# Masked scores in the probabilities' bank, queries four units ahead, and a pair swap by VectorE shuffle, in a fused attention and gated-FFN kernel

## The diff under test

The mask-and-maximum operation writes the masked scores to the probability bank, and the exponential works in place there; the next scores into a score bank wait for the maximum in place of the exponential, and the wait for the low half moves from the exponential to the maximum. q32 has four buffers in place of two, and queries are computed four units ahead. The rotary rows are swapped by a VectorE shuffle at the end of a step, in place of two DMAs. GpSimd does the previous query's subtraction between a query's multiplications and its addition. The absorbed weights of a head pair move to an earlier step, and Mh and Ml take the place of xTl. PT and the weight loads are placed anew accordingly.

```diff
CONSTS = 8
 LAG = 6
+AHEAD = 4
 NPT = 4
...
     pair, uu, qt = it * GP + s // 16, (s % 16) // 4, s % 4
     out = []
-    if qt == 2 and UPI * it + s // 4 + 3 < NU:
-        out.append(("q", UPI * it + s // 4 + 3))
-    if uu == 0 and qt == 3 and pair + 1 < NP:
-        out.append(("A", pair + 1))
+    if it == 0 and s == 0:
+        out.append(("q", AHEAD - 1))
+    if qt == 2 and UPI * it + s // 4 + AHEAD < NU:
+        out.append(("q", UPI * it + s // 4 + AHEAD))
+    if it == 0 and s == 1:
+        out.append(("A", 1))
+    if uu == 3 and qt == 1 and pair + 2 < NP:
+        out.append(("A", pair + 2))
     if s % 8 == 2 and OPI * it + s // 8 >= 2:
...
         QWh = [sb(f"QWh{i}", [P, 2, HP, P], f32r) for i in range(2)]
         QWl = [sb(f"QWl{i}", [P, 2, HP, P], f32r) for i in range(2)]
-        q32 = [sb(f"q32_{i}", [P, S]) for i in range(2)]
+        q32 = [sb(f"q32_{i}", [P, S]) for i in range(4)]
         qs = [sb(f"qs{i}", [P, S]) for i in range(2)]
...
         s_hi = sem("filler_high")
         s_wrh, s_wr = sem("rope_weights_high"), sem("rope_weights_split")
-        s_sw = [sem(f"q_swapped{i}") for i in range(2)]
+        s_sw = sem("q_swapped")
         s_qc, s_qv, s_qa, s_qh, s_ql = sem("q_copied"), sem("q_sin"), sem("q_roped"), sem("q_high"), sem("q_low")
...
         start_ctx.close()
...
+        PT = [sb(f"probsT{i}", [P, UB, P], f16) for i in range(2)]
         qh = [sb(f"qh{i}", [P, S], f32r) for i in range(4)]
...
         osb = [sb(f"osb{i}", [P, NQ, P]) for i in range(2)]
         OTh, OTl = sb("OTh", [P, GP, B * S], f32r), sb("OTl", [P, GP, B * S], f32r)
-        Mh, Ml = sb("Mh", [P, GP, D], f32r), sb("Ml", [P, GP, D], f32r)
-        PT = [sb(f"probsT{i}", [P, UB, P], f16) for i in range(NPT)]
+        Mh, Ml = (xTl[:, i, :].rearrange("p (g d) -> p g d", g=GP) for i in range(2))
+        PT += [sb(f"probsT{i}", [P, UB, P], f16) for i in range(2, NPT)]
...
             load(0, 2, 2, 0)
...
-            def swap(it, u):
-
-                i = u % 2
-                sp.wait_ge(s_qc, W(it, u + 1, UPI))
-                sp.dma_start(qs[i][KL:P:2, :], q32[i][KL + 1:P:2, :]).then_inc(s_sw[i], 16)
-                sp.dma_start(qs[i][KL + 1:P:2, :], q32[i][KL:P:2, :]).then_inc(s_sw[i], 16)
-
             def transpose_three(u):
...
                 if s % NQ == NQ - 2:
                     transpose_fourth(UPI * k + s // NQ)
-                for kind, p in fillers(k, s):
-                    if kind == "q":
-                        swap(k, p)
-                for kind, p in fillers(k, s - 3) if s >= 3 else ():
+                for kind, p in fillers(k, s - 2) if s >= 2 else ():
                     if kind in ("A", "M") and p + 2 < NP:
...
                 dst = sBank[n % 2]
                 if n >= 2:
-                    pe.wait_ge(s_exp, W(it, n - 1, SPI))
+                    pe.wait_ge(s_max, W(it, n - 1, SPI))
                 for m, (a, k) in enumerate(((qh, kTh), (qh, kTl), (ql, kTh))):
...
                 if kind == "q":
                     act.wait_ge(s_full, W(it, r + 1, RPI))
-                    if i >= 2:
-                        act.wait_ge(s_ql, W(it, i - 1, UPI))
-                    act.activation(q32[i % 2][:, :], src[:, :], ACT.Copy).then_inc(s_qc, 1)
+                    if i >= 4:
+                        act.wait_ge(s_ql, W(it, i - 3, UPI))
+                    act.activation(q32[i % 4][:, :], src[:, :], ACT.Copy).then_inc(s_qc, 1)
                 if kind == "M":
...
                 if u >= 4:
                     act.wait_ge(s_S, W(it, NQ * (u - 3), SPI))
-                act.activation(qh[u % 4][:, :], q32[u % 2][:, :], ACT.Copy).then_inc(s_qh, 1)
+                act.activation(qh[u % 4][:, :], q32[u % 4][:, :], ACT.Copy).then_inc(s_qh, 1)
...
                 w = (qt + 1) * P
                 act.wait_ge(s_max, W(it, n + 1, SPI))
-
-                if n >= 2:
-                    act.wait_ge(s_pl, W(it, n - 1, SPI))
-                act.activation(pBank[n % 2][:, 0:w], sBank[n % 2][:, 0:w], ACT.Exp, bias=nmax[:, n % 8:n % 8 + 1],
+                act.activation(pBank[n % 2][:, 0:w], pBank[n % 2][:, 0:w], ACT.Exp, bias=nmax[:, n % 8:n % 8 + 1],
                                scale=-1.0, accum_out=sums[:, (u // 2) % 4, qt * HP + u % 2:qt * HP + u % 2 + 1])\
...
                     if item[0] == "q":
                         high(it, item)
-                if s % 4 == 3 and UPI * k + s // 4 + 2 < NU:
+                if s % 4 == (3 if k == 0 and s < 8 else 0) and UPI * k + s // 4 + 2 < NU and (k or s not in (0, 4)):
                     high_query(it, UPI * k + s // 4 + 2)
...
             for s in range(SPI):
                 step(NI - 1, NI - 1, s)
+                if s == SPI - 2:
+                    act.wait_ge(s_ql, NU)
                 if s >= SPI - 2:
...
                 pool.wait_ge(s_wrh, W(it, p + 1, GP))
+                if p >= 2:
+                    pool.wait_ge(s_qa, W(it, 4 * p - 1, UPI))
                 raw = WA[p % 2][:, wR:wR + 4 * ROPE].rearrange("p (c h k) -> p c h k", c=2, h=2)
...
             def rope(it, u):
...
-                i = u % 2
-
-                pool.wait_ge(s_ql, W(it, u, UPI))
+                i, j = u % 2, u % 4
+                if u == AHEAD - 1:
+                    pool.wait_ge(s_ql, u)
                 if u % 4 == 3 and u // 4 + 1 < NP:
                     pool.wait_ge(s_wr, W(it, (u + 1) // 4 + 1, GP))
-                pool.wait_ge(s_sw[i], W(it, 32 * ((u - 3) // 2 + 1), 32 * UPI // 2))
-                pool.tensor_tensor(q32[i][KL:P, :], q32[i][KL:P, :], CQ[KL:P, :], ALU.mult)
+                pool.wait_ge(s_sw, W(it, u - AHEAD + 2, UPI))
+                pool.tensor_tensor(q32[j][KL:P, :], q32[j][KL:P, :], CQ[KL:P, :], ALU.mult)
                 pool.tensor_tensor(qs[i][KL:P, :], qs[i][KL:P, :], SQ[KL:P, :], ALU.mult).then_inc(s_qv, 1)
                 pool.wait_ge(s_qv, W(it, u + 1, UPI))
-                pool.tensor_tensor(q32[i][KL:P, :], q32[i][KL:P, :], qs[i][KL:P, :], ALU.add).then_inc(s_qa, 1)
-                low_query(it, u)
+                if u >= AHEAD:
+                    low_query(it, u - 1)
+                    pool.wait_ge(s_ql, W(it, u, UPI))
+                pool.tensor_tensor(q32[j][KL:P, :], q32[j][KL:P, :], qs[i][KL:P, :], ALU.add).then_inc(s_qa, 1)
+                if u == NU - 1:
+                    low_query(it, u)
...
             def low_query(it, u):
                 pool.wait_ge(s_qh, W(it, u + 1, UPI))
-                pool.tensor_tensor(ql[u % 4][:, :], q32[u % 2][:, :], qh[u % 4][:, :].bitcast(f32), ALU.subtract)\
+                pool.tensor_tensor(ql[u % 4][:, :], q32[u % 4][:, :], qh[u % 4][:, :].bitcast(f32), ALU.subtract)\
                     .then_inc(s_ql, 1)
...
                 pool.tensor_tensor(qs[i][KL:P, :], qs[i][KL:P, :], SQ[KL:P, :], ALU.mult).then_inc(s_qv, 1)
                 pool.wait_ge(s_qv, u + 1)
-                pool.tensor_tensor(q32[i][KL:P, :], q32[i][KL:P, :], qs[i][KL:P, :], ALU.add).then_inc(s_qa, 1)
+                pool.tensor_tensor(q32[u][KL:P, :], q32[u][KL:P, :], qs[i][KL:P, :], ALU.add).then_inc(s_qa, 1)
                 pool.wait_ge(s_qa, u + 1)
...
                                oh[:, 0, :, :].unsqueeze(3).to_broadcast([P, NT, NE, R]), ALU.mult).then_inc(s_hw, 1)
             finish_rope(2)
+            rope_weights(0, 1)
             low_query(0, 2)
...
             def step(it, k, s):
                 for kind, i in fillers(k, s):
-                    if kind == "A":
+                    if kind == "A" and i != 1:
                         rope_weights(it, i)
...
                     dve.wait_ge(s_ql, u - 1)
                 dve.stream_shuffle(qs[i][KL:P, :], src[KL:P, :], SWAP)
-                dve.tensor_tensor(q32[i][:, :], src[:, :], CQ[:, :], ALU.mult).then_inc(s_qc, 1)
+                dve.tensor_tensor(q32[u][:, :], src[:, :], CQ[:, :], ALU.mult).then_inc(s_qc, 1)
+
+            def swap(it, u):
+                dve.wait_ge(s_qc, W(it, u + 1, UPI))
+                dve.wait_ge(s_qa, W(it, u - 1, UPI))
+                dve.stream_shuffle(qs[u % 2][KL:P, :], q32[u % 4][KL:P, :], SWAP).then_inc(s_sw, 1)
...
                 w = (n % NQ + 1) * P
                 dve.wait_ge(s_S, W(it, n + 1, SPI))
-                dve.tensor_tensor_reduce(sBank[n % 2][:, 0:w], sBank[n % 2][:, 0:w], mask[:, S - w:S], -1.0, 3e38,
+                if n >= 2:
+                    dve.wait_ge(s_pl, W(it, n - 1, SPI))
+                dve.tensor_tensor_reduce(pBank[n % 2][:, 0:w], sBank[n % 2][:, 0:w], mask[:, S - w:S], -1.0, 3e38,
                                          ALU.add, ALU.min, nmax[:, n % 8:n % 8 + 1]).then_inc(s_max, 1)
...
                 if s % 8 == 0 and n >= 2 * 8:
                     normalise_block(it, OPI * k + s // 8 - 2)
+                for kind, i in fillers(k, s - 1) if s else ():
+                    if kind == "q":
+                        swap(it, i)
```

## The program it belongs to

```python
xn = _layernorm(x)
q = (_rms_norm(xn @ wq_a.T, q_norm_w) @ wq_b.T).reshape(b, s, 32, 192)
q_nope, q_pe = q[..., :128], _apply_rope(q[..., 128:], cos, sin)  # pairs (x1, x2) -> (x1*cos - x2*sin, x1*sin + x2*cos)
kv = xn @ wkv_a.T
kv_c, k_pe = kv[..., :64], _apply_rope(kv[..., 64:], cos, sin)
kv_up = (_rms_norm(kv_c, kv_norm_w) @ wkv_b.T).reshape(b, s, 32, 256)
k_nope, v = kv_up[..., :128], kv_up[..., 128:]
scores = (q_nope . k_nope + q_pe . k_pe) / sqrt(192), causal mask
s = (softmax(scores) @ v).reshape(b, s, 4096) @ wo.T
g = _silu(_L0_ffn_ref(xn, ...))      # base product + top-2 of 8 adapters of rank 16
out = x + s * g
```

## The kernel as it stood

| | before |
|---|---|
| time, median of 3 | 576.72 us |
| the profiled execution's own time | 572.99 us |
| its span in the profile | 571.2 us |
| mean granted TensorE clock | 0.975 of full |
| TensorE matmul busy | 496.5 us (87%) |
| VectorE busy | 406.7 us (71%) |
| ScalarE busy | 375.1 us (66%) |
| GpSimd busy | 369.2 us (65%) |
| VectorE: mask and row maximum (L1053), 256 times | 126.3 us |
| ScalarE: exponential (L669), 256 times | 128.7 us |
| GpSimd: rope (L786, L787, L789), 61 times each | 78.2, 78.3 and 78.1 us |
| GpSimd: low part of the query (L812), 64 times | 82.0 us |
| the two swap DMAs (qs<-q), 122 issues, 64 KB each | 2.1 us from issue to landing (median) |

### Profiler output for the unedited kernel

How to read it: one execution, slowest core, us unless ns; L and a number is a source line. 1 busy time by engine, 2 the same in 40 slices (tenths; PEclk the granted TensorE clock), 3 DMA queues, 4 the chain that set the end, 5 groups by cost and what they waited for, 6 DMA issues and landing times.

```text
span 571.2 us, 12478 instructions
## 1 busy us (share of the span) xinstructions
PE 496.5 (87%) x3984; PEld 378.8 (66%) x3984; DVE 406.7 (71%) x1155; ACT 375.1 (66%) x1050; POOL 369.2 (65%) x317
## 2 busy tenths in 40 slices
PE   4887989988998799979997899799979997898564
PEld 3766767756785578667866776677757775675443
DVE  5987675587777667767776678677767776676666
ACT  3633574578677767787677768776877687766800
POOL 0646477466767776777677866776678567866254
PEclk9999899998999999999999999999999999999778
DMA  8530084289778965686568656975696558767643
GB/s 282 184 116 0 18 151 88 57 186 162 135 111 146 192 142 107 140 194 142 102 135 198 139 98 133 195 146 98 136 196 140 109 110 175 130 112 102 112 147 129
DMA packets 183952, 77.03 MB, mean 135 GB/s; under 512 B 171312, under 2 KB 171952, under 8 KB 183792
## 3 DMA queue, kind: packets, MB, share of 16 engines
q1 hardware_dynamic: 183488, 75.66, 63.8%
q10 hardware_dynamic: 432, 1.00, 0.4%
HBM read 24.60 MB, written 2.10 MB: 47 GB/s over the span
## 4 chain that ended last, share of the span: by engine, by line
PE 41%; DVE 18%; issue 10%; POOL 10%; ACT 7%; DMA 7%; SPq 5%; POOLq 0%; ACTq 0%
PE bank L446 14%; PE bank L499 10%; DMA qs<-q 6%; PE bank L418 5%; PE bank L518 4%; POOL q L789 4%; POOL qs L787 4%; DVE bank L1053 4%; DVE probsHL L1061 4%; PE bank L462 3%; SPq L312 3%; ACT probsHL L681 2%; SPq L299 2%; ACT bank L669 1%; POOL q L786 1%
## 5 line engine op out<-in xcount | busy, mean ns | idle before, releaser
L669 ACT ACTIVATE bank<-bank,nmax 128x128 f32<-128x128 f32 (+3 forms) x256 | 128.7, 503 | 96.5 <-DVE nmax L1053 95.2
L1053 DVE CUSTOM_DVE_ANT_0 bank<-bank,mask 128x128 f32<-128x128 f32 (+3 forms) x256 | 126.3, 493 | 72.5 <-PE bank L499 71.1
L1061 DVE SCALAR_TENSOR_TENSOR probsHL<-bank,probsHL 128x128 f16<-128x128 f32 (+3 forms) x256 | 124.5, 486 | 39.0 <-ACT probsHL L681 38.0
L812 POOL TENSOR_TENSOR ql<-q,qh 128x512 fp32r<-128x512 f32 x64 | 82.0, 1282 | 70.8 <-ACT qh L660 70.7
L499 PE MATMUL bank<-kTh,qh 128*128 128x128 f32 (+3 forms) x256 | 101.8, 398 | 29.5 <-ACT bank L669 15.2
L786 POOL TENSOR_TENSOR q<-q,CQ 64x512 f32<-64x512 f32 x61 | 78.2, 1282 | 64.7 <-DMA qs<-q 61.8
L681 ACT ACTIVATE probsHL<-bank 128x128 f16<-128x128 f32 (+3 forms) x256 | 111.5, 436 | 4.1
L518 PEld LDWEIGHTS bank<-ch,probsT 128*128 128x128 f16 x1280 | 73.3, 98 | 58.0 <-issue 57.1
L518 PE MATMUL bank<-ch,probsT 128*128 128x64 f16 x1280 | 98.9, 195 | 0.0
L499 PE MATMUL bank<-kTl,qh 128*128 128x128 f32 (+3 forms) x256 | 82.6, 323 | 0.0
L499 PE MATMUL bank<-kTh,ql 128*128 128x128 f32 (+3 forms) x256 | 82.5, 322 | 0.0
(11 more groups left out here) (131 smaller groups left out, 915.1 us busy)
## 6 DMA issues: line engine op xcount, KB each, us to landing
Wbuf<-in_wp SPq DMA_DIRECT2D x16, 576.0 KB, 4.3
qs<-q SPq DMA_DIRECT2D x122, 64.0 KB, 2.1
Wbuf<-in_wp SPq DMA_DIRECT2D x16, 448.0 KB, 3.8
xin<-in_x SPq DMA_DIRECT2D x8, 256.0 KB, 5.2
probsT<-probsHL SPq DMA_TRANSPOSE x128, 3.7
Wbuf<-in_x SPq DMA_DIRECT2D x1, 2048.0 KB, 10.1
out<-acc SPq DMA_DIRECT2D x8, 256.0 KB, 2.0
Wbuf<-in_wb SPq DMA_DIRECT2D x1, 1024.0 KB, 8.7
```

The lines of the kernel that those rows point to most:

```text
L669: act.activation(pBank[n % 2][:, 0:w], sBank[n % 2][:, 0:w], ACT.Exp, bias=nmax[:, n % 8:n % 8 + 1], scale=-1.0, accum_out=sums[:, (u // 2 ...
L812: pool.tensor_tensor(ql[u % 4][:, :], q32[u % 2][:, :], qh[u % 4][:, :].bitcast(f32), ALU.subtract)\
L1053: dve.tensor_tensor_reduce(sBank[n % 2][:, 0:w], sBank[n % 2][:, 0:w], mask[:, S - w:S], -1.0, 3e38, ALU.add, ALU.min, nmax[:, n % 8:n % 8 ...
L1061: dve.scalar_tensor_tensor(out=PQ[u % 2][:, o + w:o + 2 * w], in0=pBank[n % 2][:, 0:w], scalar=PS, in1=PQ[u % 2][:, o:o + w], op0=ALU.mult ...
```

## Forecast, written ahead of the run

TensorE was taken to bound the out projections (28.20 us a round) and waits the other 30.20 us. That part would end near 27.5, 2.7 less; over eight rounds about 20 us, giving 557 us, between 541 and 572.

## Measured

The edit cost 0.7% of the run time.

The changed kernel takes 578.44 us, the median of 20 runs (576.85 to 583.08), against 575.40 us for the kernel before, the median of its 20 runs. The ratio is 1.007, with a 95% interval of 1.0045 to 1.0096: it is slower by 0.7%. Of any kernel, runs over 1.5% above its fastest, which had a lower granted clock, are left out. The profiled execution has a span of 580.0 us and a mean granted clock of 0.958, the lowest of the 20.

A forecast was written before the change was run, and what follows sets the result against it.

The forecast's parts named there:

- The change takes away all of these: Outside the out projections: GpSimd's waits for swap DMAs and qh, scores' for ql, weight loads' for the exponential all go.
- Loses a little overlap too: Waiting part: the row maximum, now behind the low half just ahead on VectorE, loses some overlap; no size given.
- VectorE's load: Waiting part: four and a half shuffles of 0.74 us raise VectorE from 21.96 to about 25.3 us, near TensorE's 25.80.
- The start and the end stay as they are: Before and after the middle rounds: the change alters no time there.
- The named way to the other side: Waiting part: VectorE becomes the limit, shuffles hold up row maxima, near 590 us; slower by over 0.5% had chance 0.09.

## Looking back

### Why the prediction was wrong

**The cause, in short.** One part of the change wins 14 of the 20 us that were forecast, and the other two lose them again. With only the two DMAs replaced by the shuffle, the kernel before went from 575 to 560.84 us (ratio 0.9755). With the deeper queue on top (queries four units ahead, GpSimd's new order, ScalarE's high half of a query at another step, the moved weights) it took 572.28 us, and with the masked scores moved as well 578.44 us. The forecast was 557 us. Outside the out projections the exchange between VectorE and ScalarE sets the pace of the steps. Either of the two losing parts makes that stretch 1.0 us longer in each round, and the deeper queue makes the start 7.1 us longer.

**"The change takes away all of these" held for most of the waits, and counting each as a gain was the step that failed.** The prediction took the part of a round without out projections, 30.20 us, to be held by waits, and priced three of them as one gain of 2.7 us a round: GpSimd's for the DMAs, GpSimd's for the high half, and the scores' weight loads' for the exponential. The part took 31.14 us in place of 27.5. The last of the three didn't go: the weight loads now wait for the row maximum, 18.0 us where it had been 19.6.

- The DMAs' wait was worth 14 us. From the end of a query's copy to the start of its rope it was 4.6 us with the DMAs and 3.3 us with the shuffle alone, in the mean of 40 units of the middle rounds. In the mean over those rounds, the scores of four units in eight started within 0.14 us of the end of their query's low half, so that they had waited for it; with the shuffle, two. The part without out projections went from 30.2 to 29.15 us. That with them went from 28.2 to 27.9, though the prediction had said that nothing done to waits could shorten it. The row of the DMA issues gives 2.1 us from issue to landing. The Trainium skill, "DMA: Bandwidth & Descriptors", section "Anatomy of one DMA — SWDGE (gpsimd) path", gives about 2.0 us of fixed cost for DMAs on GpSimd's path. The DMAs here were issued by SyncE, another path, and came close to that figure.
- The deeper queue then had nothing to win. In the changed kernel a query's low half is ready 2.9 to 8.2 us (means by unit of the round) before its scores start. That slack isn't used, because VectorE and ScalarE, which hand the row maximum, the exponential and the two halves of the probabilities to each other, pace the steps. It costs instead: 30.12 against 29.15 us a round in the part without out projections, with equal VectorE work. With GpSimd's old order and ScalarE's high half at its old step in a unit this part returned to 29.14 us, but the part with the out projections grew from 27.84 to 28.24 us. So 0.6 of the 1.0 us a round is the price of the new order. The whole kernel took 576.23 us in that run, with a start 5 us longer still and a lower clock, so the new order alone isn't the loss. The start is the larger share: the part with the out projections of the third round began 7.1 us later than with the shuffle alone (205.5 against 198.4 us), 5.8 of them lost within the first 18 steps. Which part of the deeper queue delays the start stays open.
- The earlier release of the score bank is worth 0.2 to 0.3 us a round, in the part with the out projections alone: 27.66 us, against 27.83 with the wait added and the release left out, and 27.60 against 27.86 with the masked scores moved at one step in four beside the shuffle alone. The other part took 31.12 us without the release and 31.14 us with it.

**"Loses a little overlap too" was the mis-sized term.** It had no number. The row maximum now waits for the completion of the low half right in front of it on its own engine, and starts 0.22 us later at 16 of the 32 steps of a round, 11 of the 18 outside the out projections. The wait alone, added to a kernel that had no need of it, took the part without out projections from 30.12 to 31.12 us, and the time from 572.28 to 584.42 us. That is 1.0 us of 11 x 0.22 = 2.4, as VectorE's waits for ScalarE's high half of the probabilities shrank from 2.2 to 1.2 us there. At the same mean granted clock (0.972 and 0.975, one run with the wait at each) the difference is 6 to 8 us, near the 6 us that the change lost by its first part; most runs with the wait alone had a lower clock.

**VectorE's load was forecast well, and read wrongly.** It came to 25.79 us of 31.14 (forecast 25.3): 25.0 with the shuffles alone, and 0.8 of overlap that the wait took away. I took the stretch to end 2 us above the busiest engine. A busy share of 83% looked like room, but with the shuffle cut to 64 of 512 columns, in the kernel with the masked scores in the score bank, 2.01 us less VectorE time made the part 1.95 us shorter. An engine in strict order within a loop over two engines was the limit here well below 100%. Even with the shuffles cut so, the part took 28.17 us; with whole shuffles and the waits it could not end at 27.5.

**"The start and the end stay as they are" failed for the start.** The out projections of the third round began at 206.1 us, 201.8 before. From the last row maximum to the end it was 36.6 us, 36.1 before.

**The clock took part of the rest.** Ten of the 20 runs of the change had a mean granted clock of 0.978 and took 576.9 to 577.9 us; the others, at 0.958 to 0.975, took 579.3 to 583.1 us. In the trace, at 0.958, the falls to 1.2 GHz of the middle rounds stand in or right behind the part where TensorE has gaps (26.10 us busy of 31.14 at the full clock), and add some 5 us; the trace of the kernel before has none there. Even at a clock of 0.978 the change is slower than the median of the kernel before, 575.40 us.

**The named way to the other side was the wrong one.** I had the shuffles holding up the row maxima, with 590 us; by its own terms, 576.72 + 30 x 0.74, the sum was 599. The shuffles cost VectorE what was forecast, and still win 14 us.

### What to carry to other kernels

Price each wait by what starts late behind it, not by its total: of the waits removed here one was worth 14 us and the others next to nothing. An engine that runs in strict order inside a loop with another can be the limit at 83% busy; there, an operation taken away counted nearly in full (1.95 of 2.01 us), and added waits by less than half (1.0 of 2.4 us). The way to test it is to shorten one of its operations. A change of several parts is best timed part by part: here the best kernel, 560 us, is one part of three.

### What the runs showed of the hardware

A VectorE operation that follows another with no wait starts 0.08 us before the recorded end of the first; with a wait for that operation's semaphore it starts 0.14 us after it. An unneeded wait of this kind, once per step, cost 6 to 8 us of 572 at the same granted clock. Where another VectorE operation (a shuffle of 0.74 us) stands between, the operation behind it mostly starts 0.03 us after that one's end, with the wait or without. There the wait, at one step in four, cost nothing that could be measured (560.34 against 560.84 us).
